# Routing the expert stages four blocks ahead, moving Pool's arithmetic to DVE, and overlapping stage ends

### Which function is being tuned?

```python
def _L0_ffn_ref(x, gate_w, gate_b, ew1, ew2, ew3, fc1, fc2, fc3):
    xt = x.reshape(-1, DIM)
    probs = jax.nn.sigmoid(xt @ gate_w.T + gate_b)
    w, idx = jax.lax.top_k(probs, TOP_K)
    w = w / (jnp.sum(w, axis=-1, keepdims=True) + 1e-08)
    ge = jnp.sum(jax.nn.one_hot(idx, N_EXPERTS, dtype=w.dtype) * w[..., None], axis=1)
    y = jnp.zeros_like(xt)
    for e in range(N_EXPERTS):
        h = jax.nn.silu(xt @ ew1[e].T) * (xt @ ew3[e].T)
        y = y + ge[:, e:e + 1] * (h @ ew2[e].T)
    z = jax.nn.silu(xt @ fc1.T) * (xt @ fc2.T) @ fc3.T
    return (y + z).reshape(orig_shape)
...
x = L0_attn_x                                  # (2, 2048, 256) f32
x = x + 0.5 * _L0_ffn_ref(_layernorm(x), ...)
x = x + _L0_attn_ref(_layernorm(x), ...)       # 16 heads, full softmax
x = x + 0.5 * _L0_ffn_ref(_layernorm(x), ...)
x = x + 0.5 * _L1_ffn_ref(_layernorm(x), ...)  # recurrent cell, two steps
x = x + _L1_attn_ref(_layernorm(x), ...)       # causal, relative positions
x = x + 0.5 * _L1_ffn_ref(_layernorm(x), ...)
return x
```

### Which lines change?

Four blocks (`LOOK`) are routed before the first shared one, with five buffers for x in place of three, and the positions of the first three blocks go to another PSUM bank; the gathered rows share the buffer of the return ring. The subtraction that gives the low part of h moves from Pool to DVE, which leaves Pool the scatters, the gathers, the returns and the reciprocal roots. The heads' tiles are allocated ahead of the projections to q, k and v, and the first four heads are loaded at the end of that stage. The reciprocals of the first 16 heads' denominators are computed at the end of the heads' stage. The last recurrent stage stores each finished quarter-block itself, in place of a store stage behind it. In the stages that take returns, rows are brought and added in smaller steps.

```diff
-        xhi = sb("x_hi", [P, 3, C, BLK], F32R)
-        xlo = sb("x_lo", [P, 3, C, BLK], F32R)
+        xhi = sb("x_hi", [P, 5, C, BLK], F32R)
+        xlo = sb("x_lo", [P, 5, C, BLK], F32R)
...
-        xg = sb("xg", [P, 4, TB, D])
+        xg = ret.ring[:, :, :, :].rearrange("p (r a) b d -> p r (a b) d", r=4)
...
+        LOOK = 4
+
+        def pos_bank(n):
+            return 4 if n < LOOK - 1 else 7
...
-                def rest(v, m):
-                    u = 2 * v + m
-                    pool.wait_ge(hh_ready, u + 1)
-                    nc.gpsimd.tensor_tensor(h_lo[:, v % 2, m, :], hf[:, u % 2, :], h[:, v % 2, m, :].bitcast(F32),
-                                            ALU.subtract).then_inc(hl_ready, 1)
...
-                scatter(0)
                 ln.pool_rstd(pool, 3, 1)
-                rest(0, 0)
-                rest(0, 1)
-                for v in range(NBLK - 2):
-                    rest(v + 1, 0)
-                    rest(v + 1, 1)
-                    if v + 4 < NBLK:
-                        ln.pool_rstd(pool, v + 4, v % 2)
-                    scatter(v + 1)
-                rest(NBLK - 1, 0)
-                rest(NBLK - 1, 1)
-                scatter(NBLK - 1)
-                for b in range(4):
+                for n in range(NBLK):
+                    scatter(n)
+                    if n + 4 < NBLK:
+                        ln.pool_rstd(pool, n + 4, n % 2)
+                for b in range(NX):
                     gather(b)
-                rest(NBLK, 0)
-                rest(NBLK, 1)
-                for v in range(NBLK, NV - 1):
-                    rest(v + 1, 0)
-                    if v - 4 < NX:
-                        gather(v - 4)
-                    rest(v + 1, 1)
...
 @@ moe_stage, block.tensor @@
-                positions(0)
-                transpose(1)
-                gate(1)
-                gate_transpose(1)
+                for n in range(1, LOOK):
+                    transpose(n)
+                    positions(n - 1)
+                    gate(n)
+                    gate_transpose(n)
                 up(0, 0)
                 up(0, 1)
-                for v in range(NBLK - 2):
+                for v in range(NBLK - LOOK):
                     up(v + 1, 0, (0,))
-                    positions(v + 1)
+                    positions(v + LOOK - 1)
                     up(v + 1, 0, (1,))
-                    transpose(v + 2)
+                    transpose(v + LOOK)
                     up(v + 1, 1)
-                    gate(v + 2)
+                    gate(v + LOOK)
                     down(v, 0)
-                    gate_transpose(v + 2)
+                    gate_transpose(v + LOOK)
                     down(v, 1)
...
 @@ moe_stage, block.vector @@
+                def lower_h(v, m):
+                    u = 2 * v + m
+                    dve.wait_ge(hh_ready, u + 1)
+                    nc.vector.tensor_tensor(h_lo[:, v % 2, m, :], hf[:, u % 2, :], h[:, v % 2, m, :].bitcast(F32),
+                                            ALU.subtract).then_inc(hl_ready, 1)
...
                 for v in range(NBLK, NV):
                     if v + 1 < NV:
                         hidden(v + 1, 0)
                     if v + 2 < NV:
                         lower_x(v + 2)
                     if v + 1 < NV:
+                        lower_h(v + 1, 0)
                         hidden(v + 1, 1)
+                        lower_h(v + 1, 1)
                     if v + 3 < NV:
                         rest(v + 4 - NBLK)
...
@@ load_full_head @@
+def load_full_head(k, sp, F, i, q):
+
+    row = bass.ds(i * DH, DH)
+    for base in (0, TILE_ROWS):
+        for x, tile, order in ((0, F.q_sb, (0, 1, 0)), (1, F.k_sb, (0, 0, 1))):
+            for j, part in enumerate(order):
+                dst = tile[base + j * DH:base + (j + 1) * DH, q, :].bitcast(F32)
+                sp.dma_start(dst, k.QF[x][part, row, :]).then_inc(F.qk_loaded[q], 16)
...
 @@ qkv_full_stage, block.sync @@
+                sp.wait_ge(F.ones, 4)
+                for u in range(NU):
+                    sp.wait_ge(s_parts[u], 16 * (1 + NBLK // NB))
+                for q in range(4):
+                    load_full_head(k, sp, F, q, q)
...
 @@ heads_full_stage, block.sync @@
+                sp.dma_start(rec[:, :], k.DD[0:H, :].rearrange("i (b c) -> (i b) c", b=QB)).then_inc(s_rec, 16)
+                sp.wait_ge(inverted, 1)
+                sp.dma_start(k.RD[0:H, :].rearrange("i (b c) -> (i b) c", b=QB), rec[:, :]).then_inc(s_rec, 16)
                 store(NH - 1, (NH - 1) % 2)
...
 @@ project_full_stage, block.sync @@
+            load(0, 0)
+            load(1, 1)
+            sp.wait_ge(s_rc, 1)
+            sp.dma_start(k.RD[H:2 * H, :].rearrange("i (b c) -> (i b) c", b=QB), rec).then_inc(s_rec, 16)
...
 @@ lstm_stage, block.sync @@
+            if run == 1:
+                o_t = io["out"].rearrange("b (t p) d -> p (b t) d", p=P)
+                for n in range(NBK):
+                    for t in range(NB):
+                        sp.wait_ge(x_done, 2 + n * NO + 2 * (t + 1))
+                        g = n * TB + t * (TT // NB)
+                        sp.dma_start(o_t[:, g:g + TB, :], k.X[:, g:g + TB, :]).then_inc(s_out, 16)
+                sp.wait_ge(s_out, 16 * NBK * NB)
```

More of the change, by code:

```diff
@@ L478, in gate @@
                         for w, x in ((0, 0), (0, 1), (1, 0), (1, 1)):
-                            last = nc.tensor.matmul(k.psum[0:E, 6, :], gw[w][:, c, :], (xhi, xlo)[x][:, n % 3, c, :],
+                            last = nc.tensor.matmul(k.psum[0:E, 6, :], gw[w][:, c, :], (xhi, xlo)[x][:, n % 5, c, :],
                                                     start=(c == 0 and w + x == 0), stop=(c == C - 1 and w + x == 2))
@@ L522, in down @@
                         pe.wait_ge(hl_ready, 2 * v + 2)
+                    if d == 0:
+                        pe.wait_ge(pos_free, LOOK - 1)
                     if 2 <= d < 2 * NBLK + 2:
@@ L542, in _ @@
                 pe.wait_ge(made, 2)
-                positions(0)
-                transpose(1)
-                gate(1)
-                gate_transpose(1)
+                for n in range(1, LOOK):
[3 more added lines that the diff above has]
+                    gate_transpose(n)
                 up(0, 0)
                 up(0, 1)
-                for v in range(NBLK - 2):
+                for v in range(NBLK - LOOK):
                     up(v + 1, 0, (0,))
-                    positions(v + 1)
+                    positions(v + LOOK - 1)
                     up(v + 1, 0, (1,))
-                    transpose(v + 2)
+                    transpose(v + LOOK)
                     up(v + 1, 1)
-                    gate(v + 2)
+                    gate(v + LOOK)
                     down(v, 0)
-                    gate_transpose(v + 2)
+                    gate_transpose(v + LOOK)
                     down(v, 1)
[L559 to L563, removed]
+                for v in range(NBLK - LOOK, NBLK - 1):
+                    up(v + 1, 0, (0,))
+                    if v == NBLK - LOOK:
+                        positions(NBLK - 1)
+                    up(v + 1, 0, (1,))
+                    up(v + 1, 1)
                     down(v, 0)
                     down(v, 1)
+                down(NBLK - 1, 0)
+                down(NBLK - 1, 1)
                 transpose(NBLK)
@@ L584, in upper_x @@
                         act.wait_ge(t_ready, 2 * v + c + 1)
-                        nc.scalar.copy(xhi[:, v % 3, c, :], k.psum[:, 6 + c, :]).then_inc(xh_ready, 1)
+                        nc.scalar.copy(xhi[:, v % 5, c, :], k.psum[:, 6 + c, :]).then_inc(xh_ready, 1)
                 def chance(n):
@@ L601, in hidden, with upper_h @@
                     nc.scalar.activation(sg[:, u % 2, :], k.psum[:, 2 * (u % 2), :], ACT.Sigmoid).then_inc(sg_ready, 1)
+                def upper_h(v, m):
+                    u = 2 * v + m
                     act.wait_ge(h_ready, u + 1)
                     nc.scalar.copy(h[:, v % 2, m, :], hf[:, u % 2, :]).then_inc(hh_ready, 1)
+                def hidden(v):
+                    for m in range(C):
+                        sigmoid(v, m)
+                        upper_h(v, m)
                 def split(b):
@@ L627, in _ @@
                 chance_rows(0)
[L628 to L640, removed]
+                for n in range(1, LOOK):
+                    upper_x(n)
+                    chance(n)
+                    chance_rows(n)
+                hidden(0)
+                for v in range(NBLK - LOOK):
+                    sigmoid(v + 1, 0)
+                    upper_x(v + LOOK)
+                    upper_h(v + 1, 0)
+                    sigmoid(v + 1, 1)
+                    upper_h(v + 1, 1)
+                    chance(v + LOOK)
+                    chance_rows(v + LOOK)
+                for v in range(NBLK - LOOK, NBLK - 1):
+                    hidden(v + 1)
                 split(0)
@@ L653, in _ @@
                     if v + 1 < NV:
-                        hidden(v + 1, 1)
```

(136 more changed lines are left out.)

35 lines of the change are left out of this document (15 added, 20 removed).

### What does the profiler show before the change?

How to read it: one execution, slowest core, us unless ns; L and a number is a source line. 1 busy time by engine, 2 the same in 40 slices (tenths; PEclk the granted TensorE clock), 3 DMA queues, 4 the chain that set the end, 5 groups by cost and what they waited for, 6 DMA issues and landing times. The chain is left out here.

```text
span 4545.2 us, 74572 instructions
## 1 busy us (share of the span) xinstructions
PE 3900.3 (86%) x23584; PEld 2225.5 (49%) x23584; DVE 2931.7 (65%) x5431; ACT 2287.6 (50%) x4361; POOL 953.9 (21%) x1016
## 2 busy tenths in 40 slices
PE   6587769999999999995868696749999999996698
PEld 5476623333333333323657454626656566664454
DVE  6455778888888888825746453746656666662432
ACT  2144327777777777760235221316656566554222
POOL 4555600000000000001556430712212122220000
PEclk9799869999999999967889898959989899998799
DMA  4354643223233233104245311776767666652401
GB/s 76 56 163 144 214 60 47 39 40 47 32 47 43 36 47 42 22 3 106 24 113 170 115 38 36 213 171 184 188 168 187 173 177 192 180 151 64 136 4 37
DMA packets 217552, 452.77 MB, mean 100 GB/s; under 512 B 56922, under 2 KB 129626, under 8 KB 200410
## 3 DMA queue, kind: packets, MB, share of 16 engines
q1 hardware_dynamic: 179930, 358.80, 33.9%
q0 software_dynamic: 37248, 89.24, 7.5%
HBM read 272.59 MB, written 182.63 MB: 100 GB/s over the span
## 5 line engine op out<-in xcount | busy, mean ns | idle before, releaser
L1733 DVE TENSOR_REDUCE full_tops<-psum 128x1 f32<-128x1024 f32 x1024 | 1206.6, 1219 | 182.2 <-PE psum L1637 182.1
L1690 ACT ACTIVATE full_probs<-psum 128x512 f32<-128x512 f32 x2048 | 1066.4, 602 | 308.3 <-PE psum L1609 308.1
L2200 ACT ACTIVATE causal_probs<-psum 128x512 f32<-128x512 f32 (+3 forms) x1280 | 640.6, 533 | 405.1 <-PE psum L2072 233.0
L1609 PE MATMUL psum<-full_q,full_k 49*128 49x512 f32 x2048 | 659.0, 481 | 19.1 <-ACT full_probs L1690 13.1
L2251 DVE TENSOR_REDUCE causal_tops<-psum 128x1 f32<-128x1024 f32 (+7 forms) x704 | 586.9, 858 | 116.9 <-PE psum L2123 116.6
L1609 PEld LDWEIGHTS psum<-full_q,full_k 49*128 49x128 f32 x2048 | 288.3, 189 | 610.2 <-ACT full_probs L1690 568.5
L1618 PE MATMUL psum<-full_probs,full_vh 128*32 128x512 f32 x4096 | 565.4, 625 | 0.7 <-ACT full_probs L1690 0.7
L1637 PE MATMUL psum<-full_k,full_q 48*128 48x512 f32 x2048 | 404.2, 458 | 50.5 <-DMA full_k<-qk_split 22.8
L2072 PE MATMUL psum<-causal_q,causal_k 49*128 49x512 f32 (+3 forms) x1280 | 409.7, 453 | 14.4 <-ACT causal_probs L2200 8.3
L2123 PE MATMUL psum<-causal_k,causal_q 48*128 48x512 f32 (+4 forms) x1152 | 327.7, 416 | 69.0 <-DVE causal_tops L2266 32.4
L2025 POOL DMA_DIRECT2D band_scores<-xn x256 | 185.3, 724 | 851.8 <-DVE causal_tops L2266 851.8
(11 more groups left out here) (252 smaller groups left out, 6023.7 us busy)
## 6 DMA issues: line engine op xcount, KB each, us to landing
causal_bias<-bias_tiles SPq DMA_DIRECT2D x32, 1280.0 KB, 6.4
band_scores<-xn POOLq DMA_DIRECT2D x256, 160.0 KB, 4.8
moe_w_raw<-in_moe_w SPq DMA_DIRECT2D x44, 768.0 KB, 6.3
full_q<-qk_split SPq DMA_DIRECT2D x192, 128.0 KB, 6.1
full_k<-qk_split SPq DMA_DIRECT2D x192, 128.0 KB, 7.5
causal_q<-rot_parts SPq DMA_DIRECT2D x192, 128.0 KB, 5.3
causal_k<-rot_parts SPq DMA_DIRECT2D x192, 128.0 KB, 6.3
slot_outputs<-moe_y SPq DMA_DIRECT2D x42, 512.0 KB, 3.5
```

The lines of the kernel that those rows point to most:

```text
L1609: nc.tensor.matmul(k.psum[:, b, :], k_sb[at, q, kt * P:(kt + 1) * P], q_sb[at, q, n * BLK:(n + 1) * BLK], start=True, stop=True).then_inc( ...
L1690: nc.scalar.activation(pT[:, kt % 4, n * BLK:(n + 1) * BLK], k.psum[:, bank(q, u), :], ACT.Exp).then_inc(p_ready, 1)
L1733: nc.vector.reduce_max(mx[:, q % 2, u // 2, u % 2:u % 2 + 1], src, AX_X).then_inc(m_free, 1)
L2200: nc.scalar.activation(dst, k.psum[:, bank(q, u), 0:(hi - lo) * P], ACT.Exp).then_inc(p_ready, 1)
```

### What were the times without the change?

| | |
|---|---|
| time, median of 3 runs | 4552.22 us (4530.1 to 4557.6) |
| time of the profiled execution | 4546.72 us |
| its span | 4545.2 us |
| granted TensorE clock, mean | 0.912 |
| PE busy | 3900.3 us (86%) |
| DVE busy | 2931.7 us (65%) |
| ACT busy | 2287.6 us (50%) |
| POOL busy | 953.9 us (21%) |

### Faster or slower?

Run time went down by 3.1%.

| | before | after |
|---|---|---|
| time, median | 4548.57 us | 4406.66 us (4392.84 to 4414.37) |
| ratio of the times | | 0.9691, 95% interval 0.9656 to 0.9726 |
| span of the profiled execution | 4545.2 us | 4391.3 us |

The kernel became 142 us faster, about 3.1%. The prediction said 83 us and at most 130.

What follows compares the result with a forecast made beforehand. The prediction took hand-overs between stages and a latency chain at each expert stage's start as the bound; -60 + 22 - 8 - 14 - 8 - 11 - 4 = -83 us, from 4552 to 4470 us, range 4422 to 4520.

Steps and rivals of the forecast that it cites:

- hand-overs between the stages: Whole kernel: where the change acts, no engine is full; the largest term is the hand-over from shared to routed blocks.
- the chain at the start of each expert stage: Start of each expert stage: the kernel was said to stand in a latency chain there; no separate size given.
- The move of h's lower part to DVE: Expert blocks: moving this work from Pool removes waits summing to 18.4 us; 8 us counted, because DVE gets the work.
- The rival that DVE's new work would make the kernel slower: Expert phase: 42 more DVE instructions lose up to 126 us, giving about 4595 us; slower by over 1% had chance 0.05.
- 60 us less for the gathered rows: Hand-over from shared to routed blocks: last scatter ends about three blocks earlier, taking about 60 of 68.2 us waited off.
- 22 us more for the later start: Before the first shared product: two more blocks routed first, a net 11 us per run, 22 us in all.
- The first heads loaded early: Start of the heads' stage: loads behind the last stores save 14 us of a 22.8 us wait for keys.
- The output projection: Its first product comes after 25.5 us, with a reciprocal round trip in it; 8 us off.
- the store: End of the kernel: the last 15 us hold only the output store; stored by block, about 11 us go.
- the finer returns: Stages that take returns: finer steps give perhaps 4 us.

### Why was the prediction right about the way and wrong about the size?

**Main cause of what was measured: ACT copies the next block's x while it would otherwise stand for DVE.** Before, ACT's queue held the sigmoid of a block, the upper copy of its h, and then the copy of the next block's x; the change puts the copy of x second. The forecast gave that no term. It had the kernel standing in hand-overs between the stages and in the chain at the start of each expert stage, and this is the step that failed: the kernel also stood inside the flow of the expert blocks, 21 of 160 us there. The new order, put alone into the kernel before, took the two expert stages from 870.6 to 807.3 us and the whole kernel down by 1.5% (ratio 0.985, interval 0.9814 to 0.9887); taken out of the changed kernel, the stages grew by 70 us, and the whole time by 1.1%, about 50 us. This is how it held the kernel before, in the timeline of one expert block (start, length, engine, line; in brackets the idle time before it and what ended it):

```profile
301.89 1.03 PE L471 MATMUL psum<-ident_sb,moe_xg 128*128 128x128 f32 x8
...
303.18 0.61 ACT L601 ACTIVATE moe_sg<-psum 128x512 f32<-128x512 f32 x1
...
303.33 1.83 DVE L807 TENSOR_TENSOR moe_w_lo<-moe_w_raw,moe_w_hi 128x1536 fp32r<-128x1536 f32 x1 [3.04 <-ACT moe_w_hi L610]
...
305.79 0.69 DVE L794 TENSOR_TENSOR moe_h<-psum,moe_ts 128x512 f32<-128x512 f32 x1
...
306.52 0.62 ACT L603 CAST moe_h_hi<-moe_h 128x512 fp32r<-128x512 f32 x1 [2.73 <-DVE moe_h L794]
...
307.04 1.07 ACT L585 CAST moe_x_hi<-psum 128x512 fp32r<-128x512 f32 x2
...
307.66 1.29 DVE L671 TENSOR_TENSOR moe_x_lo<-psum,moe_x_hi 128x512 fp32r<-128x512 f32 x2 [1.18 <-ACT moe_x_hi L585]
```

ACT has done the sigmoid at 303.8 and stands 2.73 us, because DVE is still splitting weights. The transposed x has been in PSUM since 302.92, but its copy is queued behind the copy of h. Then DVE stands 1.18 us for x. Where the block is tight, PE pays: DVE's x part starts at 341.15 and takes 1.29 us, and the next product starts 0.1 us after it.

```profile
341.15 1.29 DVE L671 TENSOR_TENSOR moe_x_lo<-psum,moe_x_hi 128x512 fp32r<-128x512 f32 x2 [1.17 <-ACT moe_x_hi L585]
```

```profile
342.54 0.47 PE L512 MATMUL psum<-moe_x_hi,moe_w_hi 128*128 128x512 f32 x1 [1.05 <-issue]
```

The page books that second as "issue", so no line of PE's waits named the cause. But the waits of the kernel before held a line for these products, the third longest, that the forecast passed over:

```profile
PE psum L512 <- issue: 45.1, 29, 2.1
```

With the copy of x moved alone this line is gone, and with h's lower part moved alone 36.4 us of it stay; in the changed kernel it is gone, and with the old order put back there 37.1 us of it return. In the changed kernel the x copy runs while DVE splits weights, and a block takes 9.2 us from one split to the next (261.15 to 270.39); over all 21 blocks the first expert phase takes 201 us after 233:

```profile
261.03 0.59 ACT L591 ACTIVATE moe_sg<-psum 128x512 f32<-128x512 f32 x1
261.15 1.76 DVE L814 TENSOR_TENSOR moe_w_lo<-moe_w_raw,moe_w_hi 128x1536 fp32r<-128x1536 f32 x1 [1.66 <-ACT moe_w_hi L608]
...
261.52 1.06 ACT L575 CAST moe_x_hi<-psum 128x512 fp32r<-128x512 f32 x2
...
264.16 1.28 DVE L672 TENSOR_TENSOR moe_x_lo<-psum,moe_x_hi 128x512 fp32r<-128x512 f32 x2
...
270.39 1.76 DVE L814 TENSOR_TENSOR moe_w_lo<-moe_w_raw,moe_w_hi 128x1536 fp32r<-128x1536 f32 x1 [1.66 <-ACT moe_w_hi L608]
```

With the copy moved alone, the weight split also came to meet Pool's subtraction less (2.987 to 1.758 us in the median), and how much of the 63 us is that was not separated. The order does not need it: in the changed kernel, where Pool subtracts nothing, the split takes 1.76 us with either order, and the old order costs 70 us of the stages all the same.

**The move of h's lower part to DVE, forecast at 8 us: mis-sized.** Done alone in the kernel before it gave 38 us in the expert stages and 0.8% of the time; undone in the changed kernel it cost 36 us there, and about 22 us of the whole time. The forecast took it from the 18.4 us in which PE's waits name Pool. Done alone, the move cut PE's waits for this operand to 1.9 us, the unnamed wait above from 45.1 to 36.4 us, and DVE's split of the weights from 2.987 to 1.758 us in the median; what the rest of the 38 us is was not shown. The rival that DVE's new work would make the kernel slower did not come true: DVE is busy 119 of 160 us in the changed expert phase, and PE no longer stands. The new instruction takes 0.69 us, and every second one stands 0.69 us for ACT's copy, as the rival had it, but not in PE's way. The stretch from which the rival was priced, 270 to 560 us, was not the expert phase alone: the first expert stage ends at 443 us, and most of what follows belongs to the projections.

**Routing four blocks ahead, forecast at 60 us less for the gathered rows and 22 us more for the later start: both parts came out smaller, and the net of 38 us as 18 to 34.** With two blocks ahead, and all else as changed, the expert stages took 34 us more, and the whole time 0.4%, about 18 us, with overlapping intervals. That the net came near is luck, as two errors offset each other. The wait for gathered rows did not vanish: 44.2 us are left of 68.2, and of 77.7 with two ahead in the otherwise changed kernel. The forecast had the last scatter about three blocks earlier; the change moves it by two. In the first stage Pool's last scatter instruction ended 16.7 us before PE finished the shared blocks (133.6 and 150.3 us), where it had ended 5.8 us after (184.4 and 178.6), so about 22 us sooner. But the wait fell only from 31.6 to 19.7 us there, because Pool then stood longer for the scattered token numbers to be read back, in its timeline before and after:

```profile
198.17 0.99 POOL L418 DMA_INDIRECT moe_xg<-normed,moe_ids  x1 [13.76 <-DMA moe_ids<-slot_tokens]
```

```profile
157.99 1.04 POOL L422 DMA_INDIRECT ret_ring<-normed,moe_ids  x1 [24.41 <-DMA moe_ids<-slot_tokens]
```

From this first gather to the first rows on PE it took 12 us in both kernels. By its code the sync engine reads the numbers back only when every scatter has landed; when the scatters landed, the traces do not show. The first product starts 16 to 20 us later, where 24 were taken per stage before the part that the later blocks lose again.

Read in the two expert stages, with one execution of each kernel, the parts nearly add: 63 for ACT's order, 38 for h's lower part, together 101, and the changed kernel with two blocks ahead, which holds both, is 104 us under the kernel before; four blocks give another 34, which makes the 138.

**The first heads loaded early, forecast at 14 us: nothing, and a new wait.** From the last product of the projections' stage to the first of the heads' it took 23.2 us before and 23.9 us after, in the stretches 567.50 to 590.70 and 504.80 to 528.70. The sync engine issues the 48 loads one behind the other after the last store, and the heads' first product starts 1.4 us after the last of them (528.70 after 527.25): the first and last lines of the loads in its timeline are

```profile
504.81 1.51 SPq L1307 DMA_DIRECT2D full_q<-qk_split  x3
...
525.91 1.34 SPq L1307 DMA_DIRECT2D full_k<-qk_split  x3
```

so 22 us of issuing, 0.47 us a load, replace the wait for the data. And the memsets that had to go ahead of the loads delayed the projections' stage itself, where PE stood 8.4 us for them (next section but one); from the first to the last start of its products with the split x, that stage went from 85 to 94 us.

**The output projection (8 us) and the store (11 us): right.** The first wait of the projection fell by 8.5 us. From the last product to the end of the span it took 17.4 us before and takes 6.4 us now. Of the finer returns (4 us), the wait ahead of the projections' stage fell by 4.2 us (27.5 to 23.3).

### What carries over to other kernels?

Before counting what a stage waits for, read what stands behind each wait in the same engine's queue, and whether something that is already there could go ahead of it: here the copy of x ran at 307.04 us, behind that of h, though x lay ready from 302.92. One copy moved past one wait was worth more (50 to 70 us, by the whole time and by the stages) than a deeper look-ahead (18 to 34) or relieving Pool of its subtraction (22 to 38). Time that a wait list puts under "issue" has no releaser named: look up, in the timeline, which result was finished just before the instruction started. A load issued early gains nothing where the stage's end waits for its issuing.

### What did the runs show of the hardware?

Some of DVE's instructions took longer beside Pool's work on SBUF, by about as long as that lasted, and memsets of Pool did that too. In the changed kernel's projections' stage, four memsets of Pool stand beside DVE's normalization; the first line is an earlier block of it:

```profile
393.14 1.38 DVE L133 TENSOR_SCALAR xn<-X,lnv 128x256 f32<-128x256 f32 x4 [1.17 <-POOL lnv L126]
...
479.03 7.03 POOL L1378 MEMSET full_k<- 128x2048 f32 x4
479.11 8.56 DVE L133 TENSOR_SCALAR xn<-X,lnv 128x256 f32<-128x256 f32 x4
...
487.73 1.97 PE L142 MATMUL psum<-ident_sb,xn 128*128 128x128 f32 x8 [8.37 <-DVE xn L133]
```

Four such DVE instructions take 1.38 us at 393.14 us; beside the memsets they end 1.6 us after the last of the four, and PE stands 8.37 us for them. The Trainium skill says of this, on the page "SBUF — State Buffer", section "Who interferes with whom", that VectorE and GpSimd share one pair of SBUF ports under an exclusive lock, taken by VectorE in its two-port modes and for a second SBUF input, and that whichever issues first keeps the pair while the other fully blocks. That DVE is held up, the trace shows, with 8.56 us for 1.38 us of work; the first memset began 0.08 us ahead of it. In the kernel before, a comparison of DVE on 128x144 elements took 3.29 us, while Pool's two subtractions ran from 99.51 to 102.04 us; its median is 0.302 us.

```profile
98.93 3.29 DVE L682 TENSOR_TENSOR moe_eq<-moe_pr 128x144 f32<-128x144 f32 x1
...
99.51 2.53 POOL L425 TENSOR_TENSOR moe_h_lo<-moe_h,moe_h_hi 128x512 fp32r<-128x512 f32 x2
```

In two other cases who started first did not decide: by the records DVE's comparison began 0.58 us before Pool's subtractions (98.93 and 99.51), and in the changed kernel with a Pool subtraction added that nobody reads, DVE's split of the weights began 0.43 us before that subtraction (298.62 and 299.05); both times it was DVE's that was stretched, the split from 1.76 to 3.10 us beside a Pool instruction of 1.05 us. On this point the measurement and the page's rule differ, as far as the starts in the records, rough for Pool, tell the order of issue.
